# A decoder layer: merged projections, retention in two units and one-bank logits and outputs

### Which function is being tuned?

```
x = layernorm(x + slot_attention(x))      # a: q, k swish; v; forget gates; two softmax-weighted passes
    # logits = q . (decayed k s);  p = softmax(logits);  o = p . (decayed s v);  rms-norm per head;  @ Wo
x = layernorm(x + retention(x, ctx))      # b: q = rot(x RQ), k = rot(ctx RK), v = ctx RV
    # sim = (q k^T) * causal decay;  ret = sim v;  norm per head;  ret * silu(x GW + GB);  @ OW + OB
x = layernorm(x + gelu(x W1 + B1) W2 + B2)
```

### Which lines change?

- Weights RQ with GW and RK with RV lie side by side. Keys and values are one projection of 512 columns per token half into banks 6 and 7; queries and gates one into banks 5 and 6. The values' copies by ScalarE move ahead of the queries' projection.
- Retention blocks run in units of four, on banks 4, 5, 6 and 1.
- Logits and attention output are computed for the 64 columns of each head instead of 128, so that one bank holds each; softmax, square and norm take one operation in place of two.
- Banks change for v (5), q (6), the queries' transposes, the attention weights' transposes and x2's (3), and the retention's token transposes (4). The waits follow.

```diff
-    RS = 3
-    UNITS = ((0, 1, 2), (3, 4, 5), (6, 7))
+    RS = 4
+    UNITS = ((0, 1, 2, 3), (4, 5, 6, 7))
+    SCORES = (4, 5, 6, 1)
...
     # TensorE: logits (output alike, into bank 0)
-                        mm(wide(2 + g, 0, hh), Sm[:, hh, g * T:g * T + P], kb[:, m], start=True, stop=True, skip_group_check=True)
+                        mm(narrow(2, g, 0, hh), Sm[:, hh, g * T:g * T + P], kb[:, m], start=True, stop=True, skip_group_check=True)
...
             def a_out(i):
-                after(pe, s_x2T, i - 1)
...
+            def project_two(b, srcT, w, done):
+                for c in range(NC):
+                    for m, (x_part, w_part, kk) in enumerate(three_passes(srcT, w)):
+                        last = mm(bank[b + c], x_part[:, kk, c * P:(c + 1) * P], w_part[:, kk, :],
+                                  start=m == 0, stop=m == 3 * KK - 1)
+                last.then_inc(done, 1)
...
-            def b_k(i):
+            def b_kv(i):
                 pe.wait_ge(s_cTl, i + 1)
-                pe.wait_ge(s_v, rows(i + 2))
-                project(bank[6], cT2, RK2, s_bkp)
+                pe.wait_ge(s_q, rows(i + 2))
+                after(pe, s_retT, i)
+                project_two(6, cT2, RKV2, s_bkvp)
...
             def b_qg(i):
                 pe.wait_ge(s_x1T, i + 1)
-                project(bank[5], x1T, RQ2, s_bqp)
                 pe.wait_ge(s_kcs, i + 1)
-                project(bank[6], x1T, GW2, s_bgp)
-
-            def b_v(i, b=7):
-                if b == 7:
-                    after(pe, s_rnm, i)
-                project(bank[b], cT2, RV2, s_bvp)
+                pe.wait_ge(s_vb, i + 1)
+                project_two(5, x1T, RQG2, s_bqgp)
...
     # TensorE's step: order
-                    b_v(b, 3 if late else 7)
                     b_qxT(b)
...
                     b_sum(b, UNITS[0])
                     b_scores(b, UNITS[1])
-                if c is not None and not late:
-                    b_x2T(c)
...
                     a_out(a)
-                if c is not None and late:
+                if c is not None:
                     b_x2T(c)
                 if b is not None:
                     b_sum(b, UNITS[1])
-                    b_scores(b, UNITS[2])
...
                     p_v(p)
-                if b is not None:
-                    b_sum(b, UNITS[2])
                 if a is not None:
                     a_onT(a)
...
     # ScalarE: values are copied out of banks 6 and 7, after the keys' rotation parts
-            def b_v(i, b=7):
-                act.wait_ge(s_bvp, i + 1)
+            def b_v(i):
+                act.wait_ge(s_bkvp, i + 1)
+                act.wait_ge(s_kcs, i + 1)
                 after(act, s_ret, NR * i)
...
                 if b is not None:
+                    b_v(b)
                     b_kxT(b)
...
     # VectorE
-                for g in range(KK):
-                    v.scalar_tensor_tensor(packed(lg[:, g * D:(g + 1) * D]), packed(eq[:, g * D:(g + 1) * D]), BIG, used(2 + g),
-                                           ALU.min, ALU.mult).then_inc(s_lg, 1)
-                dve.wait_ge(s_lg, 2 * i + 2)
+                v.scalar_tensor_tensor(lg[:], eq[:], BIG, bank[2], ALU.min, ALU.mult).then_inc(s_lg, 1)
+                dve.wait_ge(s_lg, i + 1)
...
                 if a is not None:
                     a_norm(a)
-                if b is not None:
-                    for n in UNITS[2]:
-                        b_mask(b, n)
-                if a is not None:
                     a_normed(a)
```

More of the change, by code:

```diff
@@ L56, in decoder_kernel, with split_weight @@
     Wq, Wk, Wv, Wf = (W2[:, 2 * n:2 * n + 2, :] for n in range(4))
-    def split_weight(name, at, start=0):
-        return (nc.alloc_sbuf_tensor(name + "h", [P, KK, D], F32R), over(name + "l", [P, KK, D], F32R, at, start))
+    def split_weight(name, at, start=0, width=D):
+        return (nc.alloc_sbuf_tensor(name + "h", [P, KK, width], F32R), over(name + "l", [P, KK, width], F32R, at, start))
     Wo, Gcol = sb("Wo", [P, KK, D]), sb("Gcol", [P, 1])
-    RQ, RK, RV, GW, OW = (sb(n, [P, KK, D]) for n in ("RQ", "RK", "RV", "GW", "OW"))
+    RQG, RKV, OW = sb("RQG", [P, KK, 2 * D]), sb("RKV", [P, KK, 2 * D]), sb("OW", [P, KK, D])
+    RQ, GW, RK, RV = RQG[:, :, 0:D], RQG[:, :, D:], RKV[:, :, 0:D], RKV[:, :, D:]
     Wq2, Wk2, Wv2 = (split_weight(w, "W2", n * PACK) for n, w in enumerate(("Wq", "Wk", "Wv")))
-    Wo2, RQ2, RK2, RV2, GW2, OW2 = (split_weight(w, w) for w in ("Wo", "RQ", "RK", "RV", "GW", "OW"))
+    Wo2, OW2 = split_weight("Wo", "Wo"), split_weight("OW", "OW")
+    RQG2, RKV2 = split_weight("RQG", "RQG", width=2 * D), split_weight("RKV", "RKV", width=2 * D)
     GB, OB, B2 = sb("GB", [P, D]), sb("OB", [P, D]), sb("B2", [P, D])
@@ L128, in decoder_kernel @@
     NR = 8
-    RS = 3
-    UNITS = ((0, 1, 2), (3, 4, 5), (6, 7))
-    Sb = work_c[:, 7 * PACK:10 * PACK].rearrange("p (n x) -> p n x", n=RS)
+    RS = 4
+    UNITS = ((0, 1, 2, 3), (4, 5, 6, 7))
+    SCORES = (4, 5, 6, 1)
+    Sb = [work_c[:, (7 + n) * PACK:(8 + n) * PACK] for n in range(3)] + [work_b[:, 7 * PACK:8 * PACK]]
     rsq = gz
@@ L153, in decoder_kernel @@
     bnF, mvF, rsF = sb("bnF", [P, 4, 6]), sb("mvF", [P, 4, 2]), sb("rsF", [P, 4])
-    bank = [nc.alloc_psum_tensor(f"bank{n}", [P, 512], F32) for n in range(8)]
+    psum = nc.alloc_psum_tensor("bank", [P, 8 * 512], F32)
+    bank = [psum[:, 512 * n:512 * (n + 1)] for n in range(8)]
     s_w_forget, s_w_v, s_w_qk, s_w_a, s_w_b, s_w_f = sem("w_forget"), sem("w_v"), sem("w_qk"), sem("w_a"), sem("w_b"), sem("w_f")
@@ L231, in decoder_kernel, with narrow, pair @@
     causal_four = Mask[:, 0, :].unsqueeze(1).to_broadcast([P, 4, P])
[L233 to L243, removed]
+    def narrow(b, g, c, hh):
+        o = g * D + (2 * c + hh) * MA
+        return bank[b][:, o:o + MA]
+    def pair(b):
+        return psum[:, 512 * b:512 * (b + 2)].rearrange("p (c x) -> p c x", c=NC)
     def both_chunks(row_bias):
@@ L248, in swapped @@
     def swapped(ap):
-        return ap.rearrange("p (n two) -> p n two", two=2)[:, :, ::-1]
+        return ap.rearrange("p c (n two) -> p c n two", two=2)[:, :, :, ::-1]
     block = nc.Block()
@@ L296, in _ @@
             sp.dma_start(xres[:], x_tok[B - 1]).then_inc(s_xres, 16)
-            sp.wait_ge(s_bvp, B - 1)
+            sp.wait_ge(s_bkvp, B - 1)
             sp.dma_start(cT[:], c_feat[B - 1]).then_inc(s_cT, 16)
@@ L332, in p_v @@
                 after(pe, s_Sb, NR * (i - 2) + 6)
-                project(bank[6], xTp2, Wv2, s_vp)
+                project(bank[5], xTp2, Wv2, s_vp)
             def p_qk(i, b, w, done, n):
@@ L340, in p_qk @@
                 after(pe, s_Sb, NR * (i - 2) + n)
+                if b == 5:
+                    pe.wait_ge(s_v, i + 1)
                 for g in range(KK):
@@ L349, in a_decay @@
                 pe.wait_ge(s_fl, i + 1)
-                after(pe, s_on, 2 * i)
+                after(pe, s_on, i)
                 for m, part in enumerate((fh, fl)):
@@ L397, in a_logits @@
                     for hh in range(2):
-                        m, m1 = slice(g * P, (g + 1) * P), slice(D + g * P, D + (g + 1) * P)
-                        mm(wide(2 + g, 0, hh), Sm[:, hh, g * T:g * T + P], kb[:, m], start=True, stop=True, skip_group_check=True)
-                        mm(wide(2 + g, 1, hh), Sm[:, hh, g * T + P:(g + 1) * T], kb01[:, m], start=True, stop=False, skip_group_check=True)
-                        last = mm(wide(2 + g, 1, hh), Sm[:, 2, (2 * hh + g) * P:(2 * hh + g + 1) * P], kb[:, m1],
+                        m, m1 = (slice(c * D + g * P + hh * MA, c * D + g * P + (hh + 1) * MA) for c in range(NC))
+                        mm(narrow(2, g, 0, hh), Sm[:, hh, g * T:g * T + P], kb[:, m], start=True, stop=True, skip_group_check=True)
+                        mm(narrow(2, g, 1, hh), Sm[:, hh, g * T + P:(g + 1) * T], kb01[:, m], start=True, stop=False, skip_group_check=True)
+                        last = mm(narrow(2, g, 1, hh), Sm[:, 2, (2 * hh + g) * P:(2 * hh + g + 1) * P], kb[:, m1],
                                   start=False, stop=True, skip_group_check=True)
@@ L405, in a_paT @@
             def a_paT(i):
-                after(pe, s_kxT, i)
-                transposes(bank[1], pa, s_pa, i + 1, s_paTp, chunk_major=False)
+                after(pe, s_qxT, i)
+                transposes(bank[3], pa, s_pa, i + 1, s_paTp, chunk_major=False)
             def a_weights(i):
@@ L432, in a_out @@
                     for hh in range(2):
-                        m, m1 = slice(g * P, (g + 1) * P), slice(D + g * P, D + (g + 1) * P)
-                        mm(wide(g, 0, hh), PT[:, hh, 2 * g * P:(2 * g + 1) * P], vs[:, m], start=True, stop=True, skip_group_check=True)
-                        mm(wide(g, 1, hh), PT[:, hh, (2 * g + 1) * P:(2 * g + 2) * P], vs[:, m1],
+                        m, m1 = (slice(c * D + g * P + hh * MA, c * D + g * P + (hh + 1) * MA) for c in range(NC))
```

(83 more changed lines are left out.)

38 lines of the change are left out of this document (17 added, 21 removed).

### Where does the old version spend its time?

How to read it: one execution, slowest core, us unless ns; L and a number is a source line. 1 busy time by engine, 2 the same in 40 slices (tenths; PEclk the granted TensorE clock), 3 DMA queues, 4 the chain that set the end, 5 groups by cost and what they waited for, 6 DMA issues and landing times. The chain is left out here.

```text
span 462.4 us, 8927 instructions
## 1 busy us (share of the span) xinstructions
PE 398.6 (86%) x3344; PEld 355.6 (77%) x3344; DVE 303.0 (66%) x582; ACT 195.0 (42%) x357; POOL 170.5 (37%) x152
## 2 busy tenths in 40 slices
PE   4798557899899989999989989997676999999992
PEld 3687547789788878978978978886653898989891
DVE  2556497759949958957966984994654456554533
ACT  4735921542543443433434253342430655545440
POOL 2101370326256075174253534614582714120301
PEclk9999967999999999999999999999795899999998
DMA  6853000001001001001000000030000000101011
GB/s 205 260 171 127 23 6 19 24 4 42 25 2 45 23 0 45 23 0 45 23 0 23 23 23 0 24 116 0 2 1 0 1 0 1 45 0 45 1 45 45
DMA packets 8517, 17.46 MB, mean 38 GB/s; under 512 B 1328, under 2 KB 2224, under 8 KB 8112
## 3 DMA queue, kind: packets, MB, share of 16 engines
q1 hardware_dynamic: 8496, 17.18, 11.4%
HBM read 15.08 MB, written 2.10 MB: 37 GB/s over the span
## 5 line engine op out<-in xcount | busy, mean ns | idle before, releaser
L1116 DVE TENSOR_TENSOR work_c<-bank,Mask 128x512 f32<-128x512 f32 x64 | 40.5, 685 | 10.0 <-PE bank L504 9.2
L970 DVE TENSOR_TENSOR hidl<-hid,hidh 128x512 fp32r<-128x512 f32 x32 | 26.8, 854 | 27.7 <-PE bank L655 14.4
L1289 POOL TENSOR_TENSOR rr<-rr,Half 128x32 f32<-128x32 f32 x8 | 44.1, 5517 | 0.6
L655 PE MATMUL bank<-W2h,hidh 128*128 128x256 f32 x128 | 36.0, 281 | 0.0
L951 ACT ACTIVATE hid<-bank,B 128x512 f32<-128x512 f32 x32 | 22.0, 688 | 33.0 <-PE bank L644 32.5
L655 PE MATMUL bank<-W2l,hidh 128*128 128x256 f32 x128 | 35.9, 280 | 0.0
L655 PE MATMUL bank<-W2h,hidl 128*128 128x256 f32 x128 | 35.8, 280 | 0.0
L1293 POOL TENSOR_TENSOR xTpl<-xTp,xTph 128x512 fp32r<-128x512 f32 x8 | 12.4, 1547 | 51.3 <-ACT xTph L687 51.2
L521 PE MATMUL bank<-work_c,work_b 128*32 128x128 f32 x512 | 27.4, 287 | 3.4 <-DVE work_c L1116 3.4
L504 PE MATMUL bank<-work_c 32*128 32x256 f32 x256 | 28.2, 408 | 0.8 <-ACT qxT L818 0.4
L521 PEld LDWEIGHTS bank<-work_c,work_b 128*32 128x32 f32 x512 | 20.3, 114 | 7.8 <-DVE work_c L1116 4.9
(11 more groups left out here) (231 smaller groups left out, 1324.9 us busy)
## 6 DMA issues: line engine op xcount, KB each, us to landing
work_c<-in_x_feat SPq DMA_DIRECT2D x8, 256.0 KB, 2.6
xTp<-in_x_feat SPq DMA_DIRECT2D x8, 256.0 KB, 2.5
xres<-in_x_tok SPq DMA_DIRECT2D x8, 256.0 KB, 2.6
cT<-in_c_feat SPq DMA_DIRECT2D x8, 256.0 KB, 2.6
W<-in_w SPq DMA_DIRECT2D x2, 1024.0 KB, 5.2
out_rows<-xo SPq DMA_DIRECT2D x4, 512.0 KB, 2.6
work_b<-in_rope SPq DMA_DIRECT2D x1, 1024.0 KB, 6.2
W<-in_wf SPq DMA_DIRECT2D x1, 256.0 KB, 2.8
```

What stands on the lines that cost most here:

```text
L655: last = mm(bank[4 + t // 2][:, (t % 2) * D:(t % 2 + 1) * D], h[:, f % HR, t * P:(t + 1) * P], w[:, f, :], start=f == 0 and t % 2 == 0 and ...
L970: v.tensor_tensor(dst, src, upper.bitcast(F32), ALU.subtract).then_inc(done, 1)
L1116: v.tensor_tensor(quarters(Sb[:, n % RS, :], 4), quarters(bank[4 + n % RS][:], 4), causal_four, ALU.mult).then_inc(s_Sb, 1)
L1289: g.tensor_tensor(dst, dst, Half[:, 0:n], ALU.pow).then_inc(s_done, 1)
```

### How fast was the old version?

| what | before |
|---|---|
| time, median of 3 runs (lowest to highest) | 465.8 us (465.63 to 466.03) |
| profiled execution: its time, its span | 464.52 us, 462.4 us |
| busy: TensorE matmul, weight load | 398.6 us (86%), 355.6 us (77%) |
| busy: VectorE, ScalarE, GpSimd | 303.0 us (66%), 195.0 us (42%), 170.5 us (37%) |
| one turn of the loop (the norm at line 1126, from 222.56 to 259.83 us) | 37.3 us |
| a pair of matmuls at lines 399 to 401, start to start (257.60 to 257.82 us) | 0.22 us |
| TensorE's idle time ahead of the matmuls at line 434 in that turn | 0.97 us |

### What was expected?

It took TensorE and, in the turn's first half, VectorE as nearly full. Sum of squares 0.7 us earlier plus 0.3 us from merged operations gave 1.0 us a turn, about 6 us over some six turns: 459.5 us, 449 to 468.

### Did it help?

Run time went up by 3.4%.

The changed kernel takes 481.99 us (median of 4 runs, 479.02 to 482.84) against 465.91 us (465.63 to 466.22): a ratio of 1.034, 95% interval 1.0298 to 1.0382. It is 16 us slower.

What follows compares the result with a forecast made beforehand.

Steps and rivals of the forecast that it cites:

- The step that failed: VectorE, second half of the turn: its 2.71 us wait for the output's squares is filled by masks that came later before.
- The sum of squares: VectorE, row's sum of squares of the output: comes about 0.7 us earlier in a turn.
- One operation for two: Softmax and norm: one operation in place of two gives 0.3 us a turn.
- The front: VectorE waits 0.6 us and 1 to 1.5 us at its two rotations and starts its masks 1.2 us later.
- The tail: From the output's norm to the next scores: stays as it was.
- Narrow logits and output: TensorE: 48 matmuls of 0.11 us each may halve, at most 2.7 us; 1.5 to 2 us taken.
- Units of four and merged columns: TensorE: a third score group goes, about 1.1 us, as much in the sums; merging projections removes little column time.
- The way to a slower end: Values copied before the queries' projection, rotation holding up TensorE: 2 us more a turn, 471 us; slower overall 0.22.

### Why was the prediction wrong?

The prediction was 459.5 us, a gain of about 1 us in each turn of the loop; 482.0 us came out, 3.4% slower. The main cause is GpSimd's queue. In both kernels the four small steps of the norm of slot attention's output stand on GpSimd behind five long operations, which start when x2, the result of the retention sublayer, is written; 9.47 us pass from x2 to the normed output. The change writes x2 1.7 us later in a turn (22.32 us behind the keys of slot attention, with which a turn is counted to begin, instead of 20.63), and no time that other engines save between x2 and the normed output can shorten the turn. At full clock a turn took 38.89 us instead of 37.26; that is 8.1 of the 16.7 us that the five turns of the loop lost, and the other 8.6 us are a lower clock of TensorE behind waits (below). With GpSimd's norm steps moved ahead of two of those operations, and nothing else altered, the changed kernel took 468.1 us; the same move in the kernel before changed nothing that can be measured (465.0 against 464.9 us).

- **The step that failed** was that filling VectorE's wait of 2.71 us for the output's squares, and an earlier sum of squares, would bring the norm forward. The wait was filled, but it was no limit: the normed output, which needs the factors `rn` from GpSimd, started 5.0 us behind the start of the sum of squares (253.95 to 258.98) where it had started 3.4 us behind (242.02 to 245.44), since GpSimd was at other work until 256.39. The kernel before showed it, had the norm been followed one engine further: there VectorE waited another 0.76 us for `rn`, on an engine without a gap.
- **The sum of squares** was to come 0.7 us earlier in a turn. It came at 26.76 us behind the keys, against 26.68: from x2 on it came 1.6 us sooner (4.44 instead of 6.05 us), and the late front of the turn ate the gain. One operation for two, counted at 0.3 us a turn, takes 0.69 us in the softmax and in the norm where two took 0.75 to 0.76, so it gives some 0.07 us at each place.
- **The front**, where VectorE was to wait for projections that now finish later, was judged rightly in kind and nearly in size. VectorE waits 0.72 and 1.09 us at its two rotations, estimated as 0.6 and 1 to 1.5; its masks start 1.7 us later behind the keys (18.54 instead of 16.85), estimated as 1.2. What was not seen is that x2 lies behind them and is the start of the chain. With the merged projections parted again x2 came 0.74 us earlier and the kernel took 474.0 us; together with the move on GpSimd the kernel took 452.3 us, 2.8% less than before the change.
- **"The tail"**, from the normed output to the next scores, was to stay, and did only at full clock. In four of the five turns of the profiled execution TensorE's granted clock fell from 2.4 to 1.2 GHz behind an idle time of 3.4 us ahead of the tail, and the tail took 8.6 to 9.7 instead of 7.1 us; in the other turn the same idle time was there and the clock held. This is a second price, 1.5 to 2.6 us a turn; the first turn loses another 1.4 us to the clock in its front. It was not bought back at this one place: with that idle time filled by repeated matmuls the tail was 7.1 us in every turn of the profiled execution, which took 473.3 us, but in one of these turns the clock fell behind another idle time, of 1.67 us ahead of the queries' transposes, and the median of five executions was 480.1 us.
- **Narrow logits and output** were to save 1.5 to 2 us of TensorE a turn. They saved none: pairs of fp32 matmuls start 0.22 us apart with 64 columns as with 128. The Trainium skill, "TensorE: Matmul & The Clock Gate", section "LDWEIGHTS (loading the stationary operand)", says that the time of a weight load in ns is the number of its columns divided by 1.2, whatever its rows. By that an estimate for the 128 columns of these weights is 107 ns a matmul, and the trace agrees with 0.11 us from one matmul to the next in both kernels; no run here changes the width of the weights, so that they set the pace is not shown.
- **Units of four and merged columns** were sized rightly: a group of 16 scores takes 1.15 us where 12 took 1.14, and 512 columns hold TensorE 0.23 to 0.24 us where 256 hold it 0.12, so merging saves none of it. The third group of scores and of sums is gone: at full clock TensorE is busy 32.6 us in a turn instead of 34.7, which is 2.1 us less where about 2.2 were forecast for the two groups. Its busy time fell by 7.7 us in all, on an engine that did not set the turn.
- **The way to a slower end** that was named, values copied before the queries' projection may start and a rotation that then holds up TensorE, happened by half: TensorE waits 1.67 us for the rotated queries, but the queries' projection starts 0.36 us behind the start of the keys' transposes, with no idle time ahead of it for the copy of the values. It was priced at 471 us, without the queue and without the clock.

With the projections parted, x2 still came 0.95 us later in a turn than before the change. By the traces the fourth mask ahead of it is not the reason: from the first mask to x2 are 3.78 us in the kernel before, the changed one and this one, for the mask filled a wait of 0.68 us that was there before. VectorE waits 0.94 us for the logits, ahead of which the values are now projected. No run moved the values back behind the logits, so this part is read from the trace and not shown by a run. What stays open is which hole lets the clock fall in which execution.

### What carries over to other kernels?

Before a wait is filled, follow the chain past it, one engine further: the next release may already be due at nearly the same time, from an engine that looks idle over the span (GpSimd, 36%) but works without a gap in just that stretch. When work is moved, look for the operation that releases the longest in-order queue, and ask whether it moves later, whatever else gets faster. And time taken from TensorE without shortening the chain comes back as holes (idle time on TensorE), which in this kernel cost clock as well.

### What did the runs show of the hardware?

The clock fell after holes of quite different length. In the changed kernel with the norm moved, TensorE stood idle for 1.67 us ahead of the queries' transposes (231.76), and from about 233.4 on matmuls of 256 columns were 0.21 us apart; in the turn before, with the same order of work, they were not, and it took 36.59 us at full clock. Granted clock and TensorE's busy time around that hole:

```profile
229.00:231.70 2.70, 1.09 (x7) 0.68 (x5) 1.97 (x4) 1.11 (x2) 0.00 (x0) 1.00 0.00 0
231.70:234.50 2.80, 2.73 (x18) 2.56 (x19) 2.49 (x5) 2.04 (x4) 0.00 (x0) 0.80 0.00 0
234.50:241.00 6.50, 6.13 (x80) 5.08 (x79) 5.36 (x12) 3.24 (x8) 0.89 (x2) 0.82 0.00 0
```

The clock is whole during the hole and falls well into the work behind it. It also comes and goes between executions of one kernel: with the norm moved, ten executions had mean clocks from 0.924 to 0.95 and took 461.8 to 470.4 us, and 19 executions of the kernel before, beside them, took 461.9 to 467.6 us at 0.961 to 0.947, while the kernel with both repairs, whose holes are 1.10 us and 0.47 us, took 452.1 to 452.7 us.
